# Last stretch with M = Wk Wq^T, its gate tiles turned by transposing DMAs two blocks ahead, and the sum for the mean made on ScalarE

**Profile.** The page is one execution under the profiler, slowest core; times in us unless marked ns, Lnnn a source line. Parts: engine busy times, 40 slices in busy tenths (PEclk is TensorE's granted clock), DMA queues, the critical chain, the costliest instruction groups (busy, mean ns, idle before and its releaser), DMA issues.

```text
span 3247.0 us, 47789 instructions; the slowest of 8 cores (3229.9 to 3247.0 us)
## 1 busy us (share of the span) xinstructions
PE 3088.6 (95%) x15626; PEld 1401.2 (43%) x15626; DVE 1518.0 (47%) x2431; ACT 1516.4 (47%) x2163; POOL 427.2 (13%) x553
## 2 busy tenths in 40 slices
PE   3599999999999999999999999999999999999996
PEld 1144444444444444444444444444444444444443
DVE  4444545454545454544454545454545442255657
ACT  3435354544435453535353535353535351345555
POOL 4030202111111202020101010101010100000000
PEclk8579999999999999999999999999999999999997
DMA  5689675747483937443424242424242427122222
GB/s 135 131 179 226 192 181 157 187 145 203 132 203 127 210 124 188 136 137 130 158 102 158 102 158 103 158 102 159 102 158 103 159 92 248 69 85 91 105 74 102
DMA packets 116350, 463.57 MB, mean 143 GB/s; under 512 B 12464, under 2 KB 20784, under 8 KB 108592
## 3 DMA queue, kind: packets, MB, share of 16 engines
q1 hardware_dynamic: 99744, 392.94, 35.5%
q0 software_dynamic: 12336, 52.90, 11.1%
q10 hardware_dynamic: 4032, 14.68, 1.4%
HBM read 470.43 MB, written 72.35 MB: 167 GB/s over the span
## 4 chain that ended last, share of the span: by engine, by line
PE 87%; DMA 5%; DVE 3%; issue 2%; ACT 1%; POOL 1%; DVEq 0%; ACTq 0%; SPq 0%; POOLq 0%
PE ps L674 33%; PE ps L782 19%; PE ps L699 9%; PE ps L878 7%; PE ps L762 5%; PE ps L795 4%; PE ps L743 3%; PE ps L881 3%; DMA w1sl<-w1s 2%; PE ps L899 1%; PE ps L913 1%; DMA w2sl<-w 1%; PE ps L806 1%; PE ps L809 1%; DMA w1sl<-w 1%
## 5 line engine op out<-in xcount | busy, mean ns | idle before, releaser
L674 PE MATMUL ps<-h2n,w1sl 128*128 128x512 bf16 x5504 | 1259.6, 383 | 22.1 <-ACT h2n L1060 12.1
L674 PEld LDWEIGHTS ps<-h2n,w1sl 128*128 128x128 bf16 x5504 | 534.5, 99 | 648.2 <-issue 67.7
L782 PE MATMUL ps<-ffn,w2sl 128*128 128x512 bf16 x2816 | 656.9, 381 | 8.6 <-DMA w2sl<-w 8.6
L1213 DVE SCALAR_TENSOR_TENSOR ffn<-ps,c_cols,gel 128x512 bf16<-128x512 f32 x336 | 252.1, 750 | 691.5 <-PE ps L674 516.6
L1009 ACT ACTIVATE gel<-ps,c_cols 128x512 bf16<-128x512 f32 x336 | 230.6, 686 | 447.6 <-PE ps L674 445.4
L782 PEld LDWEIGHTS ps<-ffn,w2sl 128*128 128x128 bf16 x2816 | 267.7, 98 | 335.0 <-issue 38.5
L1027 ACT ACTIVATE pT<-ps,negm 128x1024 bf16<-128x1024 f32 (+3 forms) x312 | 317.9, 1077 | 26.6 <-PE ps L743 26.0
L602 POOL TENSOR_TENSOR t<-qc,tab 128x512 f32<-128x512 bf16 x128 | 163.0, 1273 | 943.1 <-ACT qc L940 753.4
L878 PE MATMUL ps<-xnT,W 128*128 128x512 bf16 x1024 | 230.8, 379 | 1.2 <-DVE yh L1296 1.2
L937 ACT ACTIVATE sqb<-ps 128x512 bf16<-128x512 f32 x128 | 76.3, 596 | 293.7 <-PE ps L699 293.6
L699 PE MATMUL ps<-W,yl 128*128 128x512 bf16 x752 | 197.7, 386 | 2.1 <-DVE yh L1348 2.1
(11 more groups left out here) (134 smaller groups left out, 2930.3 us busy)
## 6 DMA issues: line engine op xcount, KB each, us to landing
w1sl<-w1s SPq DMA_DIRECT2D x330, 512.0 KB, 4.5
w2sl<-w2s SPq DMA_DIRECT2D x120, 704.0 KB, 4.8
W<-wqks SPq DMA_DIRECT2D x45, 1024.0 KB, 7.8
x<-x SPq DMA_DIRECT2D x32, 512.0 KB, 3.4
out<-x SPq DMA_DIRECT2D x32, 512.0 KB, 2.6
xr<-x ACTq DMA_DIRECT2D x28, 512.0 KB, 5.7
w1sl<-w POOLq DMA_DIRECT2D x22, 512.0 KB, 10.0
w1s<-w1sl SPq DMA_DIRECT2D x22, 512.0 KB, 9.5
```

The lines of the kernel that those rows point to most:

```text
L674: mm = pe.matmul(out=PS[:, 2 * (k % 2) + ga, :], lhsT=w1sl[K % 4][:, kc, ga * 128:(ga + 1) * 128], rhs=h2n[:, kc, :], start=(kc == 0), sto ...
L782: mm = pe.matmul(out=PS[:, c % 2, :], lhsT=w2sl[C % 3][:, fk, :], rhs=ffn[:, fk, :], start=(fk == 0), stop=(fk == PAIRS - 1))
L1213: dve.scalar_tensor_tensor(out=ffn[:, k, :], in0=PS[:, 2 * (k % 2) + 1, :], scalar=b1_c(s // NW, 1, k), in1=gel[k % 2][:], op0=ALU.add, op ...
```

**Starting point.**

| what | value |
|---|---|
| median of 3 runs | 3258.88 us |
| the profiled execution's own time | 3248.51 us |
| its span, slowest core | 3247.0 us |
| spans of the 8 cores | 3229.9 to 3247.0 us |
| TensorE busy | 3088.6 us, 95% |
| VectorE busy | 1518.0 us, 47% |
| ScalarE busy | 1516.4 us, 47% |
| TensorE busy in 2777 to 2831 us | 53.98 of 54 us |
| TensorE / VectorE / ScalarE busy in 3037 to 3091 us | 53.25 / 31.47 / 30.69 of 54 us |
| TensorE / VectorE / ScalarE busy in 3197 to 3247 us | 20.06 / 36.94 / 31.20 of 50 us |

**Computes.**

```python
def _L0_attn_ref(x, W_qkv, b_qkv, ln_w, ln_b):      # called with xn: gives s
    q, k, v = jnp.split(x @ W_qkv + b_qkv, 3, axis=-1)
    scores = jnp.einsum('bid,bjd->bij', q, k) / 512
    scores = scores * band_mask(T, 256)             # i - 255 <= j <= i
    out = jnp.einsum('bij,bjd->bid', scores, v)
    return layer_norm(out, ln_w, ln_b)
...
s = _L0_attn_ref(xn, ...)
g = silu(_L0_ffn_ref(xn, ...))   # two layers: local attention of 8 heads, gated MLP of 2730
out = x + s * g
```

**Patch.** The weights of k and q are packed transposed. Before the last stretch TensorE forms M from them in three parts of 342 columns, with the biases of q and k carried along in two bf16 columns each. The scores are then (xn M + w) times xn: there is no q projection, and the x block itself is the moving operand. What is left of the biases is two more columns behind v's weights, which give a number beta per token; VectorE adds it in the eviction of the scores. The v projection goes in three parts of 342 columns instead of two of 512. A block has 20 slots, in the order k, k, v, v, v. The tiles of g are turned by DMA, eight per block of 512 tokens, and silu is applied in place. The sum for the mean comes from a Copy pass with accumulation on ScalarE ahead of the Square pass. Slots and buffers are laid out anew.

```diff
+    Wkqv = np.stack([Wq[:, D:2 * D].T, Wq[:, 0:D].T, Wq[:, 2 * D:]])
     p["W_qkv"] = np.ascontiguousarray(
-        Wq.reshape(8, 128, 3, D).transpose(2, 1, 0, 3).reshape(3, 128, 8 * D))
+        Wkqv.reshape(3, 8, 128, D).transpose(0, 2, 1, 3).reshape(3, 128, 8 * D))
...
+NB = 20
+NPROJ = NTC * NB
+PROJ = []
...
+    _k = [(_tc, "k", m, 0) for m in range(8)]
+    _v = [(_tc, "v", _tc * 4 + i, part) for i in range(4) for part in range(3)]
+    if _tc < NTC - 1:
+        for i in range(4):
+            PROJ += _k[2 * i:2 * i + 2] + _v[3 * i:3 * i + 3]
+    else:
+        PROJ += _k + _v
+PV_AT = {5 * (it + 4): it for it in range(24)}
+S_AT = {5 * (jj + 3) + 4: jj for jj in range(25)}
+for _it, _g in zip(range(24, 32), (140, 143, 146, 150, 154, 158, 161, 164)):
+    PV_AT[_g] = _it
+for _jj, _g in zip(range(25, 32), (142, 145, 148, 152, 156, 160, 163)):
+    S_AT[_g] = _jj
+NG = 175
+NM = 24
+VP = (0, 342, 684, 1026)
...
+    def sp_gT(sp, b):
+        for kc in range(NKC):
+            sp.dma_start_transpose(out=gT[b % 2][:, :, kc, :], in_=ycur(kc, b, 0, 512)
+                                   ).then_inc(d_gT[b % 2], 16)
...
+        sp.wait_ge(pe_m, NM)
+        sp_x3(sp, 1)
+        for b in range(2):
+            sp_gT(sp, b)
+        sp_x3(sp, 2)
         for G in range(NG):
-            tc, g = divmod(G, 24)
-            if g == 4 and 1 <= tc < NTC - 1:
-                sp.wait_ge(pe_q3, tc * 24)
...
+            it = PV_AT.get(G - 7)
+            if it is not None and it % 4 == 3 and it < 24:
+                sp_gT(sp, it // 4 + 2)
...
+    def pe_mm(pe):
+        pe.wait_ge(d_W3[0], 64)
+        pe.wait_ge(d_W3[1], 64)
+        pe.wait_ge(v_b, 8)
+        for m in range(NKC):
+            for kc in range(NKC):
+                pe.matmul(out=PS[:, 2, 2 * m:2 * m + 2], lhsT=Wq3[:, kc, m * 128:(m + 1) * 128],
+                          rhs=bk_hl[:, kc, :], start=(kc == 0), stop=(kc == NKC - 1))
+        pe.matmul(out=PS[:, 2, 16:18], lhsT=ones_m[:], rhs=c_hl[:], start=True, stop=True
+                  ).then_inc(pe_w0, 1)
+        for i in range(NM):
+            part, ac = divmod(i, NKC)
+            w = VP[part + 1] - VP[part]
+            if i >= 5:
+                pe.wait_ge(a_m, i - 4)
+            for kc in range(NKC):
+                mm = pe.matmul(out=PS[:, 3 + i % 5, 0:w],
+                               lhsT=Wk3[:, kc, ac * 128:(ac + 1) * 128],
+                               rhs=Wq3[:, kc, VP[part]:VP[part + 1]],
+                               start=(kc == 0), stop=(kc == NKC - 1))
+            mm.then_inc(pe_m, 1)
...
+        if kind == "k":
+            if tc == 0:
+                pe.wait_ge(a_m, (8, 8, 16, 16, 16, 24, 24, 24)[m])
+            for kc in range(NKC):
+                mm = pe.matmul(out=PS[:, G % 3, :], lhsT=M3[:, kc, m * 128:(m + 1) * 128],
+                               rhs=xnT[tc % 3][:, kc, :], start=(kc == 0), stop=(kc == NKC - 1))
...
+            w = VP[part + 1] - VP[part]
+            for kc in range(NKC):
+                mm = pe.matmul(out=PS[:, G % 3, 0:w],
+                               lhsT=xnT[tc % 3][:, kc, (m % 4) * 128:(m % 4) * 128 + 128],
+                               rhs=Wv3[:, kc, VP[part]:VP[part + 1]],
                                start=(kc == 0), stop=(kc == NKC - 1))
...
-                                   lhsT=kT3[:, kc, b0 * 128:b0 * 128 + 128],
-                                   rhs=qT3[:, kc, q0 * 128:(q0 + c1 - c0) * 128],
+                                   lhsT=kT3[:, kc, (jj % 8) * 128:(jj % 8) * 128 + 128],
+                                   rhs=xnT[bb % 3][:, kc, q0 * 128:(q0 + c1 - c0) * 128],
...
-    def pe_t3(pe, it):
-        if it:
-            pe.wait_ge(a_si, it)
-        pe.wait_ge(v_sT, last_s(it))
-        for kc in range(NKC):
-            tr = pe.transpose(out=T16[:, kc * 128:(kc + 1) * 128], in_=ntok(kc, it * 128, 128),
-                              identity=ident[:])
-        tr.then_inc(pe_tb, 1)
...
+            if G - 1 in PV_AT:
+                it = PV_AT[G - 1]
+                acc = PS[:, 3 + 2 * (it % 2):5 + 2 * (it % 2), :]
+                act.wait_ge(pe_o3, it + 1)
+                if it >= 2:
+                    act.wait_ge(v_out, 2 * it - 2)
+                act.activation(out=sn[it % 2][:].rearrange("p (h f) -> p h f", h=2), in_=acc,
+                               func=AF.Copy, accum_out=ost["s1"][it % 2][:]).then_inc(a_s1, 1)
+                act.wait_ge(a_s1, it + 1)
+                act.activation(out=sn[it % 2][:].rearrange("p (h f) -> p h f", h=2), in_=acc,
+                               func=AF.Square, accum_out=ost["s2"][it % 2][:]).then_inc(a_s2, 1)
             if G - 2 in PV_AT:
                 it = PV_AT[G - 2]
-                act.wait_ge(v_s1, it + 1)
-                if it >= 2:
-                    act.wait_ge(v_out, 2 * it - 2)
-                act.activation(out=sn[it % 2][:].rearrange("p (h f) -> p h f", h=2),
-                               in_=PS[:, 3 + 2 * (it % 2):5 + 2 * (it % 2), :], func=AF.Square,
-                               accum_out=ost["s2"][it % 2][:]).then_inc(a_s2, 1)
+                g = gT[it // 4 % 2][:, it % 4]
+                act.wait_ge(d_gT[it // 4 % 2], 128 * (it // 8 + 1))
+                act.activation(out=g, in_=g, func=AF.Silu).then_inc(a_si, 1)
...
+    def act_mm(act):
...
+            act.activation(out=M3[:, ac, VP[part]:min(VP[part + 1], D)],
+                           in_=PS[:, 3 + i % 5, 0:min(VP[part + 1], D) - VP[part]],
+                           func=AF.Copy).then_inc(a_m, 1)
...
+    def dve_wu(dve):
+        dve.wait_ge(pe_w0, 1)
+        dve.reduce_sum(out=wcol[:], in_=PS[:, 2, 0:16].rearrange("p (m h) -> p m h", h=2),
+                       axis=AX.X).then_inc(v_w, 1)
+        dve.reduce_sum(out=csum[:], in_=PS[:, 2, 16:18], axis=AX.X).then_inc(v_w, 1)
+        dve.wait_ge(v_w, 2)
+        dve.tensor_scalar(out=cbb[:], in0=csum[:], scalar1=float(D), scalar2=0.0,
+                          op0=ALU.mult, op1=ALU.add).then_inc(v_w, 1)
+        dve.wait_ge(a_u, NKC)
+        dve.tensor_tensor(out=usum[:], in0=ucol[:, :, 0], in1=ucol[:, :, 1], op=ALU.add
+                          ).then_inc(v_u, 1)
+        dve.wait_ge(v_u, 1)
+        dve.tensor_copy(out=Wv3[:, :, D], in_=usum[:]).then_inc(v_u, 1)
+        dve.wait_ge(v_u, 2)
+        dve.tensor_tensor(out=Wv3[:, :, D + 1], in0=usum[:], in1=Wv3[:, :, D], op=ALU.subtract
+                          ).then_inc(v_u, 1)
...
-                                  op=ALU.add).then_inc(v_v3, 1)
+                dve.tensor_tensor(out=v3[tile % 8][:, VP[part]:e], in0=PS[:, G % 3, 0:e - VP[part]],
+                                  in1=bv_bc[:, VP[part]:e], op=ALU.add).then_inc(v_v3, 1)
+                if part == 2:
+                    dve.reduce_sum(out=bsum[:, tile:tile + 1], in_=PS[:, G % 3, 340:342], axis=AX.X
+                                   ).then_inc(v_b0, 1)
+                    dve.wait_ge(v_b0, tile + 1)
+                    dve.tensor_tensor(out=beta[:, tile:tile + 1], in0=bsum[:, tile:tile + 1],
+                                      in1=cbb[:], op=ALU.add).then_inc(v_be, 1)
             if G in S_AT:
                 jj = S_AT[G]
                 wd = min(384, NT - jj * 128)
                 dve.wait_ge(pe_bs, jj + 1)
                 if jj >= 6:
                     dve.wait_ge(pe_o3, jj - 3)
-                dve.tensor_tensor(out=sT3[jj % 6][:, 0:wd], in0=PS[:, 7, 0:wd],
-                                  in1=mask_band[:, 0:wd], op=ALU.mult).then_inc(v_sT, 1)
-            if G - 1 in PV_AT:
-                it = PV_AT[G - 1]
+                dve.wait_ge(v_be, jj + 1)
+                dve.scalar_tensor_tensor(out=sT3[jj % 6][:, 0:wd], in0=PS[:, 7, 0:wd],
+                                         scalar=beta[:, jj:jj + 1], in1=mask_band[:, 0:wd],
+                                         op0=ALU.add, op1=ALU.mult).then_inc(v_sT, 1)
+            if G - 2 in PV_AT:
...
-                dve.reduce_sum(out=ost["s1"][i][:], in_=PS[:, 3 + 2 * i:5 + 2 * i, :], axis=AX.XY
-                               ).then_inc(v_s1, 1)
```

More of the change, by code:

```diff
@@ L194, in groups_done, with evacs_before @@
     return [c for c in range(8) if e[pos] < 22 * (c + 1) <= e[pos + 1]]
-PV_AT = {}
-S_AT = {}
+NB = 20
+NPROJ = NTC * NB
+PROJ = []
 for _tc in range(NTC):
[L200 to L214, removed]
+    _k = [(_tc, "k", m, 0) for m in range(8)]
[14 more added lines that the diff above has]
+VP = (0, 342, 684, 1026)
+def evacs_before(G):
+    k = sum(1 for p in PROJ[:G + 1] if p[1] == "k")
+    v = sum(1 for p in PROJ[:G + 1] if p[1] == "v")
+    return k, v
 def build_program():
@@ L306, in build_program @@
     ps2.close()
[L307 to L319, removed]
-           for i in range(6)]
[L321 to L326, removed]
+    Wk3 = at("Wk3", [128, NKC, D], BF16, R2)
+    Wq3 = at("Wq3", [128, NKC, D + 2], BF16, R2 + 16384)
+    Wv3 = at("Wv3", [128, NKC, D + 2], BF16, R2 + 32800)
```

(178 more changed lines are left out.)

27 lines of the change are left out of this document (9 added, 18 removed).

**Estimate beforehand.** The prediction took TensorE to bound the last stretch until the projections end, then a drain over ScalarE and VectorE. TensorE's 115 us less, with 31 us (ring) and 16 us (last block) lost, made -68 us: 3190 us, range 3155 to 3225.

**Effect.** Faster: a run takes 3.0% less time than it did.

The changed kernel takes 3160.94 and 3161.98 us; the ratio to the kernel before is 0.9702, with a 95% interval of 0.9673 to 0.973. That is 3.0% faster.

What follows compares the result with a forecast made beforehand.

Steps and rivals of the forecast that it cites:

- TensorE bounds the stretch: Last stretch, 2777 to 3197.6 us: TensorE hardly idles until the projections end; removing the q projection's 512 matmuls saves 110.6 us.
- The transposes and their waits: TensorE in the last stretch: 256 transposes, about 26.6 us busy plus 9.2 us idle before them, counted as 25 us saved.
- M and the bias products: Added to TensorE: 192 matmuls of 342 columns, 27.7 us, plus some 5 us for bias products and start; 33 us.
- A drain 23 us shorter: After the projections: drain falls from 49.4 to some 26 us, 11 us of TensorE work comes earlier; 12 us more saved.
- A ring over ScalarE and VectorE: Per tile, from PV to next PV: about 10.9 us, 1.3 us more than TensorE, on 24 tiles; 31 us lost.
- Another 16 us lost in the last block: Last block, evicted by the same engines as the tiles before: loses some 16 us of the gain.
- The sum: 68 us less: Whole kernel: 115 us less from TensorE alone, 31 us and 16 us lost again, giving 68 us less.
- The way to the other side: Synchronous queue: eight transposing DMAs per block hold it over 20 us, x reloads late, blocks stall; about 3225 us.

**Why the prediction was right in the time and wrong in some of its terms.**

The main cause of the measured outcome is work taken from TensorE in the stretch that TensorE bounds. The last stretch went from 470.0 to 384.9 us, and with 512 matmuls of 512 columns put back, in place of the q projection, the changed kernel took as long as the one before: ratio 1.0007 (0.9993 to 1.0022), stretch 88.2 us longer. That is slightly more than the whole difference of 85.1 us, so M (29.6 us with its bias products), the lost transposes (about 14 us), the shorter drain and the new waits cancel out to within 3 us.

The forecast was 3190 us, 68 us less than before; the measured time is some 3161 us, inside the range and 29 us below the forecast. Step by step:

- **TensorE bounds the stretch, and the q projection is 110.6 us of it.** Right. Put back, it costs 88.2 us rather than 110.6, since TensorE had waits for the longer work to cover.
- **The transposes and their waits, 25 us.** The size was wrong. With the transposes left out of the kernel before, its stretch shortened by 14.0 us: 11.8 until the end of the projections, 2.2 behind it. The 9.2 us of waits next to them had been counted as won on TensorE's path, but they all lay in the drain, where TensorE waits for the other engines anyway: 15.2 us in all before, 15.7 us with the transposes left out. A wait on a path that several engines share is not removed with the instruction that shows it.
- **M and the bias products, 33 us added.** Measured 29.6 us, nearly all TensorE: 192 matmuls of 342 columns in 27.9 us are 0.145 us each, in proportion to the columns. The Trainium skill, *TensorE: Matmul & The Clock Gate*, section *Back-to-back issue gap*, gives N / 2.4 + 2.5 ns for the isolated gap at full clock, 145.0 ns for 342 columns as an estimate. The trace, a stream of weight loads and matmuls at a granted clock of 1.00, has 145.3 ns.
- **A drain 23 us shorter, for 11 us of TensorE work moved forward.** From the last projection to the end it was 49.4 us and is 30.3, so 19.1 us shorter: right in kind, 4 us too large. The work moved forward was smaller too: TensorE is busy 13.5 us in the drain of the kernel before with its transposes left out and 5.8 us in the changed kernel's, 7.7 us less. How the last block is laid out matters less than the forecast implied: with regular slots to the end the kernel took 4.1 us longer.
- **A ring over ScalarE and VectorE of 10.9 us per tile, 1.3 us more than TensorE, 31 us in all.** The mechanism was right: in the trace PV, k group and eviction take 3.87 us (4.0 forecast), the two passes 2.42 (2.5), statistics and subtraction 1.80 (2.1), v evictions, beta and the scores' eviction 2.31 (2.2), one behind the other. The size was too large, by small amounts in three links and the 0.1 us left for hand-overs: the ring is 10.40 us and TensorE's own work 9.54, so 0.86 us more per tile, 20 us in all. With VectorE's statistics and subtraction moved behind the scores' eviction, and ScalarE's Ln and Exp, which need them, one slot later, the tile fell to 9.54 us and the PV of tile 24 came 20.5 us earlier. That is one execution, the same on its eight cores.
- **Another 16 us lost in the last block.** This step failed as a term by itself. TensorE idled 5.6 us in the last block (busy 40.4 of 46 us), its first three tiles ran at TensorE's own 7.8 us, and TensorE's idle time between the start of the stretch and the end of the projections is 24 us in all, where the forecast had 47 for the ring and the last block together.
- **The sum: 68 us less.** Measured 85.1 us in the stretch: 66.0 until the end of the projections (420.6 against 354.6 us) and 19.1 in the drain. TensorE's idle time in the first part rose by 19 us, from 4.5 to 23.7, where 47 had been added: 28 us too much. M and the work moved forward were overstated as costs by 3 us each. Against this the gain was overstated by 13 us for the transposes (25 against 11.8) and by 4 for the drain: 68 + 28 + 3 + 3 - 13 - 4 = 85. That the time came out inside the range is in part luck, as these errors offset each other. The timed runs differ by 97 us; the 12 us beyond the stretch lie ahead of it or between executions of the same kernel, and no run here explains them.
- **The way to the other side, a synchronous queue held by the transposing DMAs.** It did not occur. They hold the queue 10.5 us per block, under the 20 us that were named as the limit; with three quarters of them left out the stretch stayed the same (0.5 us longer).

The sum for the mean on ScalarE, a part of the change, neither gave nor cost anything per tile: put back on VectorE the tile stayed at 10.39 us. The stretch grew by 2.6 us, on other cores by some 4, and that fell in the last three tiles.

**What to carry to other kernels.**

When work is taken from the engine that bounds a loop, lay the other engines' program order out as a ring, from the instruction that will wait back to itself, and compare its length with the bounding engine's work per round: here 10.40 against 9.54 us. If the ring is longer, look for an instruction in it that nothing in the ring needs, as the statistics here; moving it costs nothing in instructions and gave 14 us in the one execution that compares. Before a wait is counted as won, see in which part of the kernel it lies: waits in a part that another engine bounds, as the 9.2 us in the drain here, only change their place.

**What the runs showed of the hardware.**

- Small matmuls with a weight load of 128x128 each run close together: 64 of 2 columns in 1.58 us, 24.7 ns each, at a granted clock of 1.00. The forecast had allowed some 5 us for all bias products and the start. The Trainium skill, *TensorE: Matmul & The Clock Gate*, section *Back-to-back issue gap*, has an issue floor of about 25 ns for up to 64 columns, and the trace agrees.
- A transposing DMA of a 128x512 bf16 tile holds the synchronous queue for 1.27 us, a plain DMA of 512 KB for 0.33 us. The transposing DMA lands 2.5 us after issue in the median. The number of DMA packets under 512 B rose from 12464 to 47280. The loads of the x block took 7.0 us to land in the median instead of 4.8, but TensorE, ScalarE and VectorE waited for no DMA in the stretch.
- An ACTIVATE of 1024 elements with an accumulator, 1.02 us, has its readout start 0.90 us behind its own start, so a pass and its readout occupy ScalarE for 1.1 us; the next pass, which waits for it, starts 1.20 us behind the start of the first.
- The Trainium skill, *PSUM — Partial Sum Buffer*, section *PSUM bank collisions raise a hardware error*, says that two engines that read the same bank of the same partitions at the same time collide too. No run here shows such a collision: in the variant with the sum on VectorE a semaphore keeps it ahead of ScalarE's Square pass.
